# Turning six of eight token tiles by DMA transposes instead of identity matmuls, between an attention projection and a dense layer

**Trace summary.** How to read it: one execution, slowest core, us unless ns; L and a number is a source line. 1 busy time by engine, 2 the same in 40 slices (tenths; PEclk the granted TensorE clock), 3 DMA queues, 4 the chain that set the end, 5 groups by cost and what they waited for, 6 DMA issues and landing times.

```text
span 1900.5 us, 32165 instructions; the slowest of 8 cores (1898.0 to 1900.5 us)
## 1 busy us (share of the span) xinstructions
PE 1851.5 (97%) x11464; PEld 940.1 (49%) x11464; DVE 663.8 (35%) x1502; ACT 697.5 (37%) x1027; POOL 138.1 (7%) x269
## 2 busy tenths in 40 slices
PE   5999999999999999999999999999999999999997
PEld 2444455555555555555544444444565444444454
DVE  0497733333333333333410111110773122220167
ACT  2453566656665656566610111110572000000034
POOL 2100100000000000000010000000011000100000
PEclk9999999999999999999999999999999999999999
DMA  9986172222222222222284444443587544444326
GB/s 146 169 141 102 17 118 46 46 46 46 46 46 46 46 47 51 49 46 46 35 142 77 77 78 78 78 77 79 175 188 116 89 82 79 77 80 81 61 111 244
DMA packets 46664, 161.62 MB, mean 85 GB/s; under 512 B 5296, under 2 KB 7984, under 8 KB 46512
## 3 DMA queue, kind: packets, MB, share of 16 engines
q0 software_dynamic: 37008, 125.91, 40.5%
q1 hardware_dynamic: 9504, 33.66, 5.2%
HBM read 268.66 MB, written 16.78 MB: 150 GB/s over the span
## 4 chain that ended last, share of the span: by engine, by line
PE 95%; DMA 2%; issue 1%; DVE 1%; ACT 0%; POOL 0%; DVEq 0%; ACTq 0%; POOLq 0%
PE ps L549 46%; PE ps L392 23%; PE ps L477 7%; PE ps L454 6%; PE ps L346 5%; DMA XO<-xt 2%; PE ps L492 1%; PE ps L612 1%; PE ps L429 1%; PE ps L568 1%; PE ps L628 1%; PE ps L421 1%; PE ps L640 1%; PE ps L505 1%; PE ps L404 1%
## 5 line engine op out<-in xcount | busy, mean ns | idle before, releaser
L392 PE MATMUL ps<-XO,RING 128*128 128x512 bf16 x2048 | 540.4, 379 | 0.0
L797 ACT ACTIVATE PRB<-ps,ST 128x512 bf16<-128x512 f32 (+2 forms) x640 | 411.3, 644 | 272.3 <-PE ps L454 268.6
L549 PE MATMUL ps<-RING,X3T 128*128 128x512 bf16 x2048 | 457.0, 379 | 0.0
L549 PE MATMUL ps<-RING,AT 128*128 128x512 bf16 x1992 | 434.2, 379 | 0.1
L549 PEld LDWEIGHTS ps<-RING,X3T 128*128 128x128 bf16 x2048 | 198.9, 98 | 233.4
L549 PEld LDWEIGHTS ps<-RING,AT 128*128 128x128 bf16 x1992 | 193.8, 98 | 229.1 <-issue 0.2
L392 PEld LDWEIGHTS ps<-XO,RING 128*128 128x128 bf16 x2048 | 189.5, 98 | 149.8 <-issue 7.6
L477 PEld LDWEIGHTS ps<-KV,PRB 128*128 128x128 bf16 x2304 | 183.2, 98 | 149.4 <-issue 0.6
L477 PE MATMUL ps<-KV,PRB 128*128 128x129 bf16 x2304 | 235.9, 221 | 0.2 <-DVE PRB L1049 0.2
L454 PE MATMUL ps<-QT,KV 128*128 128x512 bf16 (+3 forms) x768 | 229.3, 326 | 0.5 <-DVE KV L1026 0.5
L816 ACT ACTIVATE AU<-ps 128x512 bf16<-128x512 f32 x64 | 38.2, 597 | 353.1 <-PE ps L549 353.1
(11 more groups left out here) (147 smaller groups left out, 1184.5 us busy)
## 6 DMA issues: line engine op xcount, KB each, us to landing
RING<-wq POOLq DMA_DIRECT2D x64, 512.0 KB, 6.2
RING<-wo POOLq DMA_DIRECT2D x64, 512.0 KB, 6.1
RING<-wb POOLq DMA_DIRECT2D x64, 512.0 KB, 6.2
out<-OUT SPq DMA_DIRECT2D x17, 512.0 KB, 2.8
XT<-xt POOLq DMA_DIRECT2D x16, 512.0 KB, 24.8
STG<-xq SPq DMA_DIRECT2D x16, 512.0 KB, 6.0
XQR<-xq SPq DMA_DIRECT2D x16, 512.0 KB, 4.5
XO<-xt POOLq DMA_DIRECT2D x15, 512.0 KB, 25.0
```

Source lines behind the costliest of these rows:

```text
L392: ins = e.matmul(out=self.bk(banks[half]), lhsT=self.RING[:, col:col + 128], rhs=self.XO[:, 16384 * half + 512 * ic:16384 * half + 512 * ( ...
L549: ins = e.matmul(out=self.bk(b), lhsT=A[:, a:a + 128], rhs=self.RING[:, off + 512 * c:off + 512 * (c + 1)], start=(start and c == 0), stop ...
L797: e.activation(out=self.PRB[:, pb:pb + tot], in_=self.bk(J % 2, 0, tot), func=AF.Exp, bias=self.st(24 + h % 3), scale=ISQ).then_inc(self.s ...
```

**Starting point.**

- median of 3 runs: 1902.05 us (1901.7 to 1903.13)
- profiled execution, its own time: 1902.09 us
- its span on the slowest core (core 5): 1900.5 us
- TensorE busy: 1851.5 us, 97% of the span
- TensorE's share of the chain that ended last: 95%
- VectorE, ScalarE busy: 663.8 us, 697.5 us
- mean granted TensorE clock: 0.996 on every core
- residual input into XQR, STG, 512 KB each: 4.5 us, 6.0 us from issue to landing (median)

**Computes.**

```python
x = hidden_states                                         # (4, 2048, 4096)
x = x + layernorm(attention(layernorm(x), Wq, Wk_down, Wv_down, Wk_up, Wv_up, Wo))
h = layernorm(x)
logits = h @ W_router.T                                   # 8 experts, the top 2 weighted by softmax
base = h @ W_base.T + b_base                              # 4096 x 4096
lora = einsum(combine * (h @ A.T), B) * 2.0               # rank 16 per expert
x = x + layernorm(base + lora)
```

**Modification.** For tiles 0 to 5 the identity matmuls and ScalarE's copies are gone. Instead ScalarE, in the middle of the projection two tiles later, waits for the tile's four adds and issues one DMA transpose from AU to X3T, 128x4096 elements of bf16, 1 MB. TensorE waits for a tile's DMA semaphore ahead of the tile's first router or dense matmul. Tiles 6 and 7 are turned as before, with their semaphore counts renumbered.

```diff
+        self.l_x3t = [sem(f"l_x3t{i}") for i in range(6)]
...
 def pe_turn_x(self, e, t, f, pair):
         e.wait_ge(self.s_add, 4 * t + f + 1)
         if t == 7:
             if f == 0:
-                e.wait_ge(self.s_tc, 28)
+                e.wait_ge(self.s_tc, 4)
             else:
                 e.wait_ge(self.s_tcv, f)
-        elif t == 6:
-            e.wait_ge(self.s_tc, 23 if f == 0 else 24 + f)
-        elif 4 * t + f >= 2:
-            e.wait_ge(self.s_tc, 4 * t + f - 1)
+        elif f == 0:
+            e.wait_ge(self.s_ev, 52)
         else:
-            e.wait_ge(self.s_ev, 52 if f == 0 else 54)
+            e.wait_ge(self.s_tc, f)
...
 def pe_project(self, e):
-                if t >= 2 and u % 2 == 1:
-                    self.pe_turn_x(e, t - 2, u // 2, u // 2 % 2)
...
 def pe_layer(self, e):
         e.wait_ge(self.l_wra, 64)
-        e.wait_ge(self.s_tc, 24)
         for t in range(4):
+            e.wait_ge(self.l_x3t[t], 16)
             self.pe_router(e, t)
             self.pe_turn_x(e, 6, t, 0)
...
                 if u == 0:
                     if t == 4:
                         e.wait_ge(self.s_tcv, 4)
+                    if t < 6:
+                        e.wait_ge(self.l_x3t[t], 16)
...
 def act_turn_x(self, e, t, f, pair):
-        e.wait_ge(self.s_t2, 4 * t + f + 1)
+        e.wait_ge(self.s_t2, f + 1)
...
 def act_project(self, e):
-                if t >= 2 and u % 2 == 1:
-                    self.act_turn_x(e, t - 2, u // 2, u // 2 % 2)
+                if t >= 2 and u == 3:
+                    e.wait_ge(self.s_add, 4 * (t - 2) + 4)
+                    e.dma_start_transpose(out=AP(self.X3T, 128 * (t - 2), [[32768, 128], [1024, 32], [1, 128]]),
+                                          in_=self.AU[:, 4096 * (t - 2):4096 * (t - 1)]).then_inc(self.l_x3t[t - 2], 16)
...
 def dve_turn_x(self, e, f):
-        e.wait_ge(self.s_t2, 28 + f + 1)
+        e.wait_ge(self.s_t2, 4 + f + 1)
```

**Outcome.** Change in run time: +4.0%.

The changed kernel takes 1974.3 to 1984.7 us, against 1901.7 to 1903.1 us before: a ratio of 1.040, 95% interval 1.036 to 1.045, slower by about 77 us. The forecast was 1896.5 us. In some executions the cores of one die show a lower granted clock and the time is much longer (2229 us before, 2299 us after); the times given are those of the others.

What follows compares the result with a forecast made beforehand. TensorE was taken to bound the kernel where the change acts, with VectorE's period of about 8.0 us per tile binding next. The sum was 1902 - 7 (earlier dense layer) + 1.5 (crowding) = 1896.5 us, range 1889 to 1914.

Steps and rivals of the forecast that it cites:

- The gain: Turns of tiles 0 to 5: 12 us off TensorE, but VectorE's period lets the dense layer start only about 7 us earlier.
- The price of the transposes: DMA queues, already at share 0.83: crowding takes back 1 to 2 us, since loads issued two tiles ahead hide some 10.
- The way to slower: Transposes at 160 GB/s fill queues or hold ScalarE 6.6 us; tiles need about 13 us, total about 1910; slower's chance 0.35.

**Why the prediction was wrong.**

The main cause: a DMA transpose holds the stream of the engine that issues it until most of its data has moved (58 to 76% of its 4128 packets at the ends of the six holds on the slowest core), and beside other loads it moves at a fraction of its own speed. On ScalarE six such holds of 6 to 38 us, 92.9 us in all on the slowest core, stood ahead of the PSUM evictions that VectorE's statistics and, through the residual adds, TensorE's turns of tile 6 wait for. The first dense matmul came 72 us later than before, and the kernel took 1974 to 1985 us instead of 1902. With the same transposes and no residual loads beside them, every hold was 4.7 to 7.0 us and the kernel took 1912 us. The removed loads were not themselves waited for: in the changed kernel no engine waited for a residual load in this stage.

Point by point:

- The gain: removing 24 groups of eight identity matmuls saves TensorE 10.8 us and the copies' wait 1.3 us, but VectorE's period of 8 us per tile leaves 7 us of it. This was right in its mechanism. With the transposes simply left out, the kernel took 1895.1 us, 5.2 us under the kernel before on the same chip. The first turn of tile 6 moved from 1401.3 to 1393.1 us, where 1394 was forecast. Some of this was given back at TensorE's lower clock: after 4.8 us of idling the granted clock was 0.50, and the next router's 32 matmuls took 3.83 us instead of 2.06.
- The price of the transposes: 1 to 2 us of the gain were taken off for crowding, because residual loads are issued two tiles ahead. This is the term that failed. The lead of 10 us covers late loads, and the loss did not come through late loads: it came through ScalarE's stream, for which the sum had no term. It measured in two parts. The transposes with the queues to themselves cost 16 us (1911.0 us, one execution, against 1895.1 us with none): 5 us of hold per tile make a tile take 10.4 us instead of 8. Meeting other loads cost another 62 to 74 us (1974 to 1985 against 1911 to 1912 us).
- The way to slower: a transpose takes 6.6 us at 160 GB/s, the queues' rate under weight loads before, or holds ScalarE as long; a tile takes 13 us, 10 of 25 us stay hidden, and the time is 1910 us. It named the right place. That transposes by themselves did take 1911 us is partly luck: the hold was 5 us and a tile took 10.4 us, and the lead of the loads, from which the hidden 10 us came, does nothing for an eviction that stands behind a hold. What it lacked is that a transpose slows down far more than by sharing: its 256-byte packets took 22 ns each alone (216 GB/s), 62 ns beside residual loads and 153 ns beside weight loads, where all queues together moved only 77 GB/s (weight loads alone: 160).
- It isn't the bytes or the size of the packets. A plain copy of the same 1 MB to the same addresses in the same 256-byte pieces took 18 ns per packet beside residual loads, with 299 GB/s over all queues, and the kernel took 1910 us with it. Two of its six issues on the slowest core did hold ScalarE for 12 us, those with half or more of the copy before still to move, so a long queue of small packets alone also reaches the issuing engine.
- It isn't ScalarE alone either. With the transposes issued by SyncE the kernel took 1953.5 us: ScalarE ran on, but the last two transposes met the first weight loads, the first of these held SyncE for 35 us ahead of the last residual loads, and TensorE waited 20 us for weights and 25 us for the last adds.
- Which loads cost most depends on who issues. With ScalarE issuing it is the residual loads: without them the kernel took 1912 us, though the weights loaded as before; with the weights held back until the last transpose had landed, it took 1955 to 1963 us. With SyncE issuing both, the four transposes that met only residual loads held it for 7 to 11 us on every core, and the two that met weights for 15 to 36 us.

The Trainium skill ("Advanced Engine Details and Errata", X-Bar Transpose) expects 350 to 400 GB/s of such transposes. The trace disagrees: 216 GB/s with the queues to themselves, and beside residual loads 0.67 MB in 18 us, 37 GB/s. The measurement decides.

Open is why a transpose and a plain load slow each other inside the DMA engines. The traces show the stretched packets and the fallen total, not the mechanism. Nor do they show what makes a hold long: every hold of 10.6 us or more began with three or four residual loads in flight, but so did eight of the 25 that took 6.0 to 7.0 us. The cost of these meetings also can't be split exactly between residual and weight loads: the holds differ from core to core and between executions, and the two sets of runs weren't taken together with the changed kernel. Not run either: the same transposes issued at a place in ScalarE's stream where no eviction stands right behind them.

**What to carry to other kernels.**

Price a DMA transpose by what it holds, not only by its bytes: here 5 us of the issuing engine's stream per 1 MB alone, 6 to 38 us beside other loads. What these runs suggest, though no run did both, is to issue it from an engine with nothing urgent behind it, and only when the queues are quiet. In this stage, where loads run all the time, identity matmuls of 0.45 us per eight blocks were cheaper even on the engine that bounds the kernel. And before crediting work taken off the bounding engine, look for the next one's period: of 12 us here 5.2 reached the end.

**What the runs showed of the hardware that was not expected.**

- The hold of an undisturbed transpose (128x4096 bf16) was 4.7 to 5.0 us, 6.7 to 7.0 for the first one in the kernel, and it landed 6.7 us after its issue (8.6 to 9.0 for the first one). A plain copy of the same bytes was issued in 0.6 us where the copy before had nearly landed.
- The transpose moved 4128 packets per 1 MB, 4096 of them of 256 bytes, and one packet's time went from 22 ns alone to 62 ns beside residual loads and 153 ns beside weight loads.
- TensorE at the clock's lower level after idling (0.50 to 0.54 in the windows) cost 1.6 to 1.8 us on each router of 32 matmuls that followed a wait.
